# A decoder layer with routed experts: the tables of expert tiles made in four parts inside the next round

## The diff under test

`table` and `wide_table` get a `part` argument: the same instructions in the same order, cut into parts of 4, 5, 4 and 5 (2 in the last table, which has no update of `given`). The table that stood at the end of round c is now made in round c + 1, on the same counts: part 0 behind `rt(1)`, part 1 behind `rt(2)`, part 2 behind `rt(6)`, part 3 behind `rt(7)`. The table that stood at the end of round 8 is made behind the rounds, each part after one of the first four units' products, and the last table after the next four. `tab_done` is raised in part 3. No instruction is added or dropped, and the other engines' streams stay as they are.

```diff
-            def table(base, shift, step, at, n):
+            def table(base, shift, step, at, n, part):
...
+                if part == 0:
+                    tlink(nc.vector.tensor_tensor(cnt[:], carry[:], base[:], ALU.subtract))
...
+                if part == 1:
+                    tlink(nc.vector.tensor_tensor_scan(cum[:], onesf[:], ready[:], 0.0, ALU.mult, ALU.add))
...
+                if part == 2:
+                    tlink(nc.vector.tensor_reduce(tsum[:, 0, 0:n], tge[:, 0:n], AX.X, ALU.add))
...
+                if part == 3:
+                    tlink(nc.vector.tensor_copy(eoff[:, slots], tsum[:, 0, 0:n]))
+                    steps[0] += 1
+                    nc.vector.tensor_copy(rowt[:, slots], tsum[:, 1, 0:n]).then_inc(t_step, 1)
+                    dve.wait_ge(t_step, steps[0])
+                    dve.sem_inc(tab_done, 1)
+
+            def wide_table(c, part):
+
+                if c < 2:
+                    return
                 n = TB + 1 if c == 2 else TB
...
+                table(region, ALU.is_ge, PAIR, TB * (c - 2) + 1 if c > 2 else 0, n, part)
+                if part == 3:
+                    tlink(nc.vector.tensor_scalar(cum[:], cum[:], float(PAIR * n), None, ALU.min))
+                    tlink(nc.vector.tensor_tensor(given[:, 0:E], given[:, 0:E], cum[:], ALU.add))
+                    tlink(nc.vector.tensor_tensor(given[:, 1:E], given[:, 1:E], cum[:, 0:E - 1], ALU.subtract))
@@ attend_round
                 mid(7)
                 rt(1)
+                wide_table(c - 2, 0)
                 if front:
                     weights(c + 1, 0)
                 rt(2)
+                wide_table(c - 2, 1)
                 expert_units(first[2:3])
                 rt(3, 4, 5, 6)
+                wide_table(c - 2, 2)
                 expert_units(first[3:])
                 mid(8)
                 rt(7)
+                wide_table(c - 2, 3)
                 if front:
                     weights(c + 1, 1)
                 expert_units(second[0:1])
@@ behind attend_round(c)
-                if c >= 3:
-                    wide_table(c - 1)
...
+            late = units(LAST_TILES)
+            for part in range(4):
+                expert_units(late[part:part + 1])
+                wide_table(NCH - 1, part)
             dve.wait_ge(idx_done, NCH)
             nc.vector.tensor_copy(zidx[:], carry[:]).then_inc(zidx_done, 1)
-            table(regbase, ALU.is_gt, P, WIDE, LATE)
-            expert_units(units(LAST_TILES))
+            for part in range(4):
+                expert_units(late[4 + part:5 + part])
+                table(regbase, ALU.is_gt, P, WIDE, LATE, part)
+            expert_units(late[8:])
```

More of the change, by code:

```diff
@@ L1753, in table @@
                 counts = T // step
[L1754 to L1776, removed]
-                n = TB + 1 if c == 2 else TB
[L1779 to L1785, removed]
+                if part == 0:
+                    tlink(nc.vector.tensor_tensor(cnt[:], carry[:], base[:], ALU.subtract))
+                    tlink(nc.vector.tensor_tensor(kcmp[:, :, 0:counts], cnt[:].unsqueeze(2).to_broadcast([P, E, counts]),
+                                                  kstep[:, :, 0:(counts - 1) * jump + 1:jump], shift))
+                    tlink(nc.vector.tensor_reduce(ntl[:], kcmp[:, :, 0:counts], AX.X, ALU.add))
+                    tlink(nc.vector.scalar_tensor_tensor(ready[:], ntl[:], float(step), given[:, 0:E], ALU.mult, ALU.subtract))
@@ new lines, in table @@
+                if part == 1:
+                    tlink(nc.vector.tensor_tensor_scan(cum[:], onesf[:], ready[:], 0.0, ALU.mult, ALU.add))
+                    tlink(nc.vector.tensor_tensor(ahead[:], given[:, 1:E + 1], given[:, 0:E], ALU.subtract))
+                    tlink(nc.vector.scalar_tensor_tensor(skip[:], ahead[:], float(REG), ready[:], ALU.add, ALU.subtract))
+                    tlink(nc.vector.tensor_tensor(tge[:, 0:n], starts.unsqueeze(2).to_broadcast(shape),
+                                                  cum[:].unsqueeze(1).to_broadcast(shape), ALU.is_ge))
+                    tlink(nc.vector.tensor_tensor(tw[:, 0:n], tge[:, 0:n], skip[:].unsqueeze(1).to_broadcast(shape), ALU.mult))
@@ new lines, in table @@
+                if part == 2:
+                    tlink(nc.vector.tensor_reduce(tsum[:, 0, 0:n], tge[:, 0:n], AX.X, ALU.add))
+                    tlink(nc.vector.tensor_reduce(tsum[:, 1, 0:n], tw[:, 0:n], AX.X, ALU.add))
+                    tlink(nc.vector.tensor_scalar(tsum[:, 0, 0:n], tsum[:, 0, 0:n], float(E - 1), float(P), ALU.min, ALU.mult))
+                    tlink(nc.vector.scalar_tensor_tensor(tsum[:, 1, 0:n], tsum[:, 1, 0:n], given[:, 0:1], starts,
+                                                         ALU.add, ALU.add))
```

4 lines of the change are left out of this document (added).

## What the kernel has to compute

```
x = _layernorm(x + state_space_scan(x))          # 4096 tokens of 128
x = _layernorm(x + gated_attention(x, context))  # 64 sequences of 64, 4 heads
x = _layernorm(x + experts(x))

def experts(x):                                  # E = 8 experts, the best 2 of each token
    probs = softmax(x @ gate_w)
    weights, indices = top_k(probs, 2)
    weights = weights / weights.sum(-1)
    for i in range(E):
        wi = where(indices == i, weights, 0).sum(-1)
        h = silu(x @ w1[i]) * (x @ w3[i])
        out = out + (h @ w2[i]) * wi[..., None]
```

## Baseline

| | |
|---|---|
| median of 3 runs (lowest to highest) | 673.35 us (670.22 to 676.47) |
| the profiled execution: its own time, span of its trace | 673.09 us, 671.5 us |
| busy in the span: PE, DVE, POOL, ACT | 79%, 65%, 55%, 48% |
| rounds 4 to 8 | 354.8 to 513.3 us |
| tiles behind the rounds, end | 513.3 to 634.4 us, 634.4 to 671.5 us |

### Its profile

The page is one execution under the profiler, slowest core; times in us unless marked ns, Lnnn a source line. Parts: engine busy times, 40 slices in busy tenths (PEclk is TensorE's granted clock), DMA queues, the critical chain, the costliest instruction groups (busy, mean ns, idle before and its releaser), DMA issues.

```text
span 671.5 us, 10788 instructions
## 1 busy us (share of the span) xinstructions
PE 532.9 (79%) x3387; PEld 377.5 (56%) x3387; DVE 433.3 (65%) x862; ACT 321.3 (48%) x727; POOL 370.7 (55%) x301
## 2 busy tenths in 40 slices
PE   2588999898999988787575599797996999999700
PEld 0334445353443545676564488686875888889600
DVE  1499989999999992179888774656646222222165
ACT  1464766868677653322222255454543233333327
POOL 1487979898897964211666433626375333323351
PEclk9999999999999999555555599898998899999955
DMA  5334435453544434473243857353646456888494
GB/s 155 127 125 162 132 127 177 149 170 130 175 162 169 172 129 79 91 111 63 64 100 62 217 178 208 95 182 101 198 130 228 137 167 198 288 264 289 140 265 111
DMA packets 83319, 104.51 MB, mean 156 GB/s; under 512 B 40784, under 2 KB 64592, under 8 KB 83136
## 3 DMA queue, kind: packets, MB, share of 16 engines
q1 hardware_dynamic: 74576, 90.99, 45.8%
q0 software_dynamic: 4320, 8.92, 3.8%
q10 hardware_dynamic: 4368, 3.93, 2.1%
HBM read 91.48 MB, written 12.34 MB: 155 GB/s over the span
## 4 chain that ended last, share of the span: by engine, by line
PE 32%; POOL 21%; issue 15%; DVE 13%; DMA 7%; ACT 4%; SPq 1%; POOLq 0%; ACTq 0%; DVEq 0%
POOL hc L644 13%; PE pB L1067 10%; PE pq L1080 5%; PE py L822 4%; PE py L1067 3%; POOL y_dram L749 2%; PE pa L983 2%; DMA dx<-in_ctx_T 2%; ACT x_all L1461 1%; DMA x_all<-y_dram 1%; PE pC L1001 1%; PE pq L1050 1%; POOL xg_dram L740 1%; POOL bcs L608 1%; POOL bc_rest L600 1%
## 5 line engine op out<-in xcount | busy, mean ns | idle before, releaser
L644 POOL TENSOR_TENSOR hc<-h,Crep 128x1024 f32<-128x1024 f32 x64 | 149.6, 2355 | 14.6 <-DVE h L1511 13.2
L749 POOL DMA_INDIRECT y_dram<-dx,xin x71 | 69.0, 972 | 131.0 <-ACT dx L1382 121.8
L822 PE MATMUL py<-hc,ident 128*128 128x512 f32 x256 | 120.6, 598 | 7.6 <-POOL hc L644 7.6
L1067 PE MATMUL pB<-Crep,wslot 128*128 128x256 f32 (+1 forms) x556 | 113.5, 348 | 8.9 <-DVE Crep L1793 6.8
L1067 PEld LDWEIGHTS pB<-Crep,wslot 128*128 128x128 f32 x556 | 86.7, 198 | 25.1 <-DVE Crep L1793 10.8
L1502 DVE TENSOR_TENSOR u<-dx,pC 128x1024 f32<-128x1024 f32 x64 | 77.3, 1207 | 17.4 <-PE pC L811 17.3
L822 PEld LDWEIGHTS py<-hc,ident 128*128 128x128 f32 x256 | 46.9, 189 | 53.2 <-issue 37.7
L1511 DVE TENSOR_TENSOR_SCAN h<-pB,u 128x1024 f32<-128x1024 f32 x32 | 73.1, 2284 | 0.9 <-ACT pB L1200 0.6
L1511 DVE TENSOR_TENSOR_SCAN h<-pa,u 128x1024 f32<-128x1024 f32 x32 | 73.1, 2284 | 0.0
L1793 DVE TENSOR_TENSOR u<-u,pB 128x512 f32<-128x512 f32 x36 | 24.7, 687 | 72.0 <-PE pB L1067 63.1
L1793 DVE TENSOR_TENSOR Crep<-u,pB 128x512 f32<-128x512 f32 x35 | 24.0, 687 | 64.7 <-PE pB L1067 50.2
(11 more groups left out here) (225 smaller groups left out, 956.5 us busy)
## 6 DMA issues: line engine op xcount, KB each, us to landing
wslot<-in_expert_w SPq DMA_DIRECT2D x46, 768.0 KB, 4.9
Crep<-c_dram SPq DMA_DIRECT2D x64, 512.0 KB, 3.8
h<-m_dram SPq DMA_DIRECT2D x16, 256.0 KB, 5.0
xin<-xg_dram SPq DMA_DIRECT2D x25, 130.0 KB, 3.9
cT_st<-in_ctx_T SPq DMA_DIRECT2D x8, 256.0 KB, 4.0
dx<-in_ctx_T SPq DMA_DIRECT2D x8, 256.0 KB, 3.5
delta<-in_ctx_tok SPq DMA_DIRECT2D x32, 64.0 KB
hc<-y_dram SPq DMA_DIRECT2D x8, 256.0 KB, 8.5
```

The source lines that it names most:

```text
L644: nc.gpsimd.tensor_tensor(hc[:, K % 4], h[:, K % 3], Crep[:, K % 4].rearrange("p a t -> p (a t)"), ALU.mult).then_inc(hc_done, 1)
L749: nc.gpsimd.indirect_dma_start(out=y2_dram, out_offset=bass.IndirectOffsetOnAxis(ap=xin[:, i % NX, a, D:D + 1].bitcast(i32), axis=0), in_= ...
L822: last = nc.tensor.matmul(py[:], ident[:], hc[:, K % 4, i * CH:(i + 1) * CH], start=False, stop=(K % STEPS == STEPS - 1 and i == 1))
L1067: last = nc.tensor.matmul(bank[:, o * a * P:(o + 1) * a * P], wslot[:, i % NW, stage * F + f * P:stage * F + (f + 1) * P], xgT[i % 2][:, 0 ...
```

## On the chip

Run time went down by 2.7%.

| | before | changed | ratio, 95% interval |
|---|---|---|---|
| medians of the same session, 10 runs each | 672.2 us (667.87 to 676.47) | 654.62 us (650.71 to 656.86) | 0.9733 [0.9701, 0.9765] |
| the same kernel beside three experiments | 672.17 us | 654.22 us | 0.9718 [0.9655, 0.978] |
| the same kernel beside two more | 672.6 us | 655.68 us | 0.9745 [0.9704, 0.9786] |

The medians are of all runs, while the ratios and intervals leave out the few runs that came out over 1.5% above the fastest of their kernel, so the two can differ in the last digits.

The account below looks back on a forecast made before the run. PE was taken to wait for DVE's tables between rounds, losing idle time and clock. Gains of 20.2 us less costs 1.0, 0.7, 0.5 and 0.2 left 17.8 us; from 673.09 us that gave 655.3, forecast 655.5, range 650.5 to 664.

Parts of the forecast that it names:

- The four waits of 14.1 us: PE's idle time in rounds 6 and 7 (7.34 us together), round 8 (0.50) and behind the rounds (6.29) would go.
- 20.2 less 0.7: Gain of 20.2 us in idle time and low clock, less 0.5 in round 7 and 0.2 in rounds 6 and 8.
- Leaving the tables of rounds 3 and 4 at no gain: Ends of rounds 3 and 4: PE waits there for loads, not DVE, so removing the tables gives nothing.
- the clock does not come back: Rival, chance 0.10: other short waits keep PE's clock low, only idle time is saved, 661.4 us.
- 6.1 charged: Low clock behind PE's waits: 1.7 us each in rounds 6 and 7, 2.7 us behind the rounds.
- 1.0 us was charged: Round 4: part 3 delays SP's load of tile 0, so round 5 begins later; cost between 0 and 1.5 us.
- could not slip through beside a mask: Round 4: by the skill's list, part 3's casts take the shared ports, so the cost of 0 would fall away.
- I take nothing for it: Round 5: part 2 moves the product beside POOL's mask; 1.4 us if held, but charged 0 because one operand is in PSUM.
- 0.7 us for part 3 ahead of the attention weights: Round 5: part 3 behind a held `mid(8)` makes the attention weights late for PE's weighted values; 0.5 to 0.7 us.
- the rival of late loads: Chance 0.10: tile 21 or first tiles of rounds 7 and 8 come 2 us late in three places; 661.3 us.
- the parts lie on the path: Rival, chance 0.07: DVE's gaps in rounds 5 to 8 are unusable, 2.5 us gained, 670.6 us.
- the rival "slower": Chance 0.04: tables come x us too late for SP's loads, eating the gain from x = 6.1; 679.5 us at x = 8.

Follow-up runs that it names:

- filler: Kernel before plus unread products on PE during its waits ahead of the logits in rounds 6 and 7 and behind the rounds; 665.01 us, ratio 0.988.
- rounds_only: Changed kernel with parts only inside the rounds, both last tables whole ahead of the first product behind the rounds; 664.04 us, ratio 0.9847.
- part2_behind: Changed kernel with part 2, in round 5 alone, moved behind the product of the round's fourth unit; 652.74 us, ratio 0.9702.
- both_moves: Changed kernel with the first wide table whole at round 3's end and round 5's part 2 behind the fourth unit's product; 651.94 us, ratio 0.9714.
- early_whole: Changed kernel with whole tables at the ends of rounds 3 and 4, parts from round 6 on, part 2 behind the fourth unit's product; 651.83 us, ratio 0.9693.
- early_again: `early_whole` measured again beside the changed kernel on one chip; 650.74 us, ratio 0.967 to the kernel before.

## Review

### Why the prediction came out as it did

**What bounds the kernel: as predicted.** The four waits of 14.1 us went, and rounds 6 to 8 and the tail gained 5.40 + 5.04 + 0.66 + 8.80 = 19.9 us; the prediction had 20.2 less 0.7 there. Leaving the tables of rounds 3 and 4 at no gain was right: PE's wait before round 4's logits shrank from 5.8 to 1.5 us and the round did not get shorter.

**The clock: as predicted.** The rival "the clock does not come back" falls with the rows at 1.00, and `filler` shows the clock's share alone: 5.8 us, with 6.1 charged.

**Round 4: right in size, on average.** 1.0 us was charged; the load was 0.52 us later in the profiled pair, and 0.9 us is the mean over 13 traces. The path was that of the prediction, the mask in front of `rt(7)` included, only that L1679 was held and not the next step. The other 1.24 us of the profiled stage are the landing of the heads' load (7.97 us after 6.73). That part 3's casts could not slip through beside a mask, as the prediction has it, no run shows: none of them lay beside one.

**Round 5: wrong, by 1 us and in its mechanism.** The step that failed is "I take nothing for it". The prediction asked whether the moved *product* would be held by POOL's mask, found that one of its inputs is in PSUM and that it would not, and dropped the 1.4 us bound. That half holds: in `rounds_only` the product lay beside the mask for 0.40 us and took 0.69. (POOL is busy for 84% of the phase of the earlier trace rows and not all the time, which leaves the reading standing.) But part 2 itself stands in front of the product, its last instruction has two inputs in SBUF, and it was held 3.08 us.

The Trainium skill, SBUF — State Buffer, section "Who interferes with whom", has the rule that a DVE instruction with two SBUF inputs contends with a GpSimd (POOL) instruction that reads SBUF. That they contend the trace bears out, at 3.08 us for L1771. The prediction quoted the rule and applied it to the neighbours of the table, not to the table's instructions. In `part2_behind` L1770 took 2.30 us, a TENSOR_SCALAR with one input. The same section of the Trainium skill lists that operation among those that can take the shared ports.

The second step, 0.7 us for part 3 ahead of the attention weights, rested on `mid(8)` (L1629) being held by the mask, and it was not: the hold had moved to L1771. The delay of those weights was seen only with part 2 behind the product, as 1.00 us in `part2_behind` and 1.03 in `both_moves` for parts 2 and 3 together; in the changed kernel PE did not wait for them. Round 5 cost 36.2 - 34.5 = 1.7 us where 0.7 was charged.

**Round 7: as predicted,** 0.49 us for 0.5, and gone in `early_whole` with part 2 behind the product. **Behind the rounds:** the parts fit in the gaps, but the tiles' period with a part in it is 5.94 us and not 5.83 (turns at 507.87, 513.81, 519.75), because the twelve products of a tile take 3.10 us and not 2.99; over four tiles that is 0.4 us, which the prediction took as 0. Tile 21's load was in time, so the rival of late loads falls. So does the one that the parts lie on the path: from round 5 on PE waits behind a part only in rounds 5 and 7. (In the rival "slower" the prediction's own formula gives x = 6.4 for the whole gain of 18.8 us, and not 6.1.)

**The sum.** By stages 19.9 - 0.9 - 1.7 = 17.3 us; the medians differ by 17.6, and 17.8 was predicted. That the total came out so near is partly luck: the miss of 1 us in round 5 was set off by 0.4 us in rounds 6 to 8 and the tail, and the difference to the medians is less than the runs of one kernel scatter.

**What stays open.** Why PE's products behind the rounds take 0.11 us more beside a part of the table (no wait is recorded), and 1.8 of the 4.9 us by which `early_again` is ahead, which may be scatter.

### What to carry to other kernels

A serial chain of small instructions between two stages costs the idle time of the engine behind it and the clock behind that idle time; here 5.4 us for a table of 4.2 us. Cut into parts and put in gaps it cost between nothing and 1.7 us a round. When a chain is moved, look at what each of its own instructions will stand beside, not only at what it delays: an instruction of 0.23 us was the one that stood 3 us. And leave it where it was in the rounds in which the engine waits for something else anyway: the version that did so was the faster one.

### What the runs showed of the hardware

An instruction of 4 columns, 0.23 us alone, took 3.08 to 3.10 us beside a POOL TENSOR_TENSOR of 2.36 us. It had begun 0.69 us ahead of POOL's recorded start (400.52 and 401.21), so by the records coming first did not help it. One with a single input took 2.30 us in the same place, and a product with one input in PSUM was not held (0.69 us, 0.40 of them beside POOL). Unread products on PE during a wait made the kernel before 1.2% faster. And the clock behind the same wait for the heads' context was not the same in each run: 0.50 to 0.74 over 7 us where PE had stood idle 4.3 to 6.9 us, enough to move a stage by 1.1 us with nothing else changed.
